# Int8 weight quantization on GpSimd instead of VectorE, in an attention and int8 feed-forward kernel on eight cores

### Which function is being tuned?

```python
x = x + layernorm(attn(layernorm(x)))          # 16 heads of 128, Wq, Wk, Wv, Wo
x = x + layernorm(ffn(layernorm(x)))

def ffn(x, weight, bias):                      # weight: 2048 x 2048 f32
    w_scale = clip(max(abs(weight), axis=1), 1e-08, None) / 127.0
    w_q = clip(round(weight / w_scale), -128, 127).astype(int8)
    x_scale = maximum(max(abs(x), axis=2) / 127.0, 1e-12)
    x_q = clip(round(x / x_scale), -128, 127).astype(int8)
    acc = einsum('bnd,od->bno', x_q.astype(int32), w_q.astype(int32))
    return acc.astype(f32) * x_scale * w_scale + bias
```

### What was edited?

In the weight loop `quant_peel` runs its elementwise operations on GpSimd instead of VectorE, in pieces of 256 columns instead of 512, with work tiles in `bpc` and `oth` instead of `fp0`, `fp1` and `fpu`. The fused last step (add -128, subtract) is two operations on GpSimd. The weight loop always transposes into `psA` and the activation loop into `psB`, where both alternated. The ScalarE copies of a row block follow all of its transposes instead of being interleaved by piece. The absolute maximum, the scales and the activation loop stay on VectorE.

```diff
--- before.py
+++ after.py
@@ -649,42 +649,67 @@
                 dma_out(sc_r2[128 * tt:128 * (tt + 1), sl], ya[t_][:, sl],
                         reads=yk, writes=[K("sc_r2", tt, 2 * h2), K("sc_r2", tt, 2 * h2 + 1)])
 
-    def quant_peel(src_buf, src_keys, rcol, rkey, col, hname_lname, pp):
+    def quant_peel(src_buf, src_keys, rcol, rkey, col, hname_lname, pp,
+                   eng="vector", bufs=None):
         d3 = lnh3 if hname_lname == "lnxh" else lnl3
         ps = psA if pp == 0 else psB
         ps_ = ps3A if pp == 0 else ps3B
         pk = PSa if pp == 0 else PSb
-        for pc in range(4):
-            sl = src_buf[:, 512 * pc:512 * (pc + 1)]
-            ts(fp0[:, :], sl, rcol, 128.5, ALU.mult, ALU.add,
-               reads=list(src_keys) + [rkey], writes=[K("fp0")])
-            vcopy(fp1[:, :], fp0[:, :], reads=[K("fp0")], writes=[K("fp1")])
+        if bufs is None:
+            A, kA, B, kB, U, kU, W_ = fp0, K("fp0"), fp1, K("fp1"), fpu, K("fpu"), 512
+        else:
+            A, kA, B, kB, U, kU, W_ = bufs
+        npc = 2048 // W_
+
+        def tseng(out_ap, in_ap, s1, s2, op0, op1, reads, writes):
+            p.op(eng, lambda e, o=out_ap, i=in_ap, a=s1, b=s2, x=op0, y=op1:
+                 e.tensor_scalar(o, i, a, b, x, y), reads=reads, writes=writes)
+
+        for pc in range(npc):
+            sl = src_buf[:, W_ * pc:W_ * (pc + 1)]
+            Asl, Bsl, Usl = A[:, 0:W_], B[:, 0:W_], U[:, 0:W_]
+            tseng(Asl, sl, rcol, 128.5, ALU.mult, ALU.add,
+                  reads=list(src_keys) + [rkey], writes=[kA])
+            p.op(eng, lambda e, o=Bsl, i=Asl: e.tensor_copy(o, i),
+                 reads=[kA], writes=[kB])
             for hv in PEEL:
-                ts(fpu[:, :], fp1[:, :], hv, hv, ALU.is_ge, ALU.mult,
-                   reads=[K("fp1")], writes=[K("fpu")])
-                vsub(fp1[:, :], fp1[:, :], fpu[:, :],
-                     reads=[K("fp1"), K("fpu")], writes=[K("fp1")])
-            p.op("vector", lambda e, o=fp1[:, :], i=fp0[:, :], i1=fp1[:, :]:
-                 e.scalar_tensor_tensor(o, i, -128.0, i1, ALU.add, ALU.subtract),
-                 reads=[K("fp0"), K("fp1")], writes=[K("fp1")])
-            for j in range(4):
-                tr(ps[:, 512 * pc + 128 * j:512 * pc + 128 * (j + 1)],
-                   fp1[:, 128 * j:128 * (j + 1)], reads=[K("fp1")], writes=[pk[pc]])
-            dh = d3[:, 4 * pc:4 * pc + 4, 128 * col:128 * (col + 1)]
-            hk = [K(hname_lname, 4 * pc + j, col) for j in range(4)]
-            p.op("scalar", lambda e, o=dh, i=ps_[:, 4 * pc:4 * pc + 4, :]:
-                 e.copy(o, i), reads=[pk[pc]], writes=hk)
+                tseng(Usl, Bsl, hv, hv, ALU.is_ge, ALU.mult,
+                      reads=[kB], writes=[kU])
+                p.op(eng, lambda e, o=Bsl, a=Bsl, b=Usl: e.tensor_sub(o, a, b),
+                     reads=[kB, kU], writes=[kB])
+            if eng == "vector":
+                p.op(eng, lambda e, o=Bsl, i=Asl, i1=Bsl:
+                     e.scalar_tensor_tensor(o, i, -128.0, i1, ALU.add, ALU.subtract),
+                     reads=[kA, kB], writes=[kB])
+            else:
+                tseng(Asl, Asl, -128.0, None, ALU.add, ALU.bypass,
+                      reads=[kA], writes=[kA])
+                p.op(eng, lambda e, o=Bsl, a=Asl, b=Bsl: e.tensor_sub(o, a, b),
+                     reads=[kA, kB], writes=[kB])
+            for j in range(W_ // 128):
+                tr(ps[:, W_ * pc + 128 * j:W_ * pc + 128 * (j + 1)],
+                   Bsl[:, 128 * j:128 * (j + 1)], reads=[kB],
+                   writes=[pk[(W_ * pc + 128 * j) // 512]])
+        for bq in range(4):
+            dh = d3[:, 4 * bq:4 * bq + 4, 128 * col:128 * (col + 1)]
+            hk = [K(hname_lname, 4 * bq + j, col) for j in range(4)]
+            p.op("scalar", lambda e, o=dh, i=ps_[:, 4 * bq:4 * bq + 4, :]:
+                 e.copy(o, i), reads=[pk[bq]], writes=hk)
 
     for oc in range(NC_):
         dma_in(wrow[:, :], w_d["wf"][128 * oc:128 * (oc + 1), :], writes=[K("wrow"), K("wrow", 0), K("wrow", 1)])
         wam = st3[:, 48:49]
-        reduce_absmax(wam, wrow[:, :], reads=[K("wrow")], writes=[K("wam")])
+        reduce_absmax(wam, wrow[:, :], reads=[K("wrow", 0), K("wrow", 1)],
+                      writes=[K("wam")])
         wscol = st3[:, oc:oc + 1]
         ts(wscol, wam, 1e-8, 1.0 / 127.0, ALU.max, ALU.mult,
            reads=[K("wam")], writes=[K("ws", oc)])
         wrc = st3[:, 49:50]
         recip(wrc, wscol, reads=[K("ws", oc)], writes=[K("wrc")])
-        quant_peel(wrow, [K("wrow")], wrc, K("wrc"), oc, "lnxl", oc % 2)
+        quant_peel(wrow, [K("wrow", 0), K("wrow", 1)], wrc, K("wrc"), oc,
+                   "lnxl", 0, eng="gpsimd",
+                   bufs=(bpc[:, 0:256], K("bpc"), bpc[:, 256:512], K("bpc2"),
+                         oth[:, 0:256], K("othu"), 256))
         r32_guard(wscol, K("ws", oc), st3[:, 51:52], K("sc51"),
                   st3[:, 52:53], K("sc52"))
 
@@ -712,7 +737,7 @@
            reads=[K("xam")], writes=[K("xs", tt)])
         xrcol = st3[:, 32 + tt:33 + tt]
         recip(xrcol, xscol, reads=[K("xs", tt)], writes=[K("xr", tt)])
-        quant_peel(ptb, [K("ptb")], xrcol, K("xr", tt), tt, "lnxh", tt % 2)
+        quant_peel(ptb, [K("ptb")], xrcol, K("xr", tt), tt, "lnxh", 1)
         xs32col = st[:, 48 + tt:49 + tt]
         vcopy(xs32col, xscol, reads=[K("xs", tt)], writes=[K("xs32", tt)])
         r32_guard(xs32col, K("xs32", tt), st3[:, 53:54], K("sc53"),
```

### Where does the old version spend its time?

One profiled execution on the slowest core, in us unless ns is written; L12 is line 12 of the kernel. 1 busy time (PEld: TensorE's weight loads), 2 busy tenths in 40 slices (PEclk: granted clock), 3 DMA queues, 4 the chain that ended last, 5 costly groups with the idle time before them and its releaser, 6 DMA issues.

```text
span 12176.5 us, 101218 instructions; the slowest of 8 cores (12047.0 to 12176.5 us)
## 1 busy us (share of the span) xinstructions
PE 6746.1 (55%) x32261; PEld 4291.1 (35%) x32261; DVE 4333.5 (36%) x11081; ACT 1909.3 (16%) x3457; POOL 104.8 (1%) x200
## 2 busy tenths in 40 slices
PE   4787777777787777677678776666100000022111
PEld 2445545545545545544544554223000000011000
DVE  3212222212212222222222222111577777765555
ACT  2112212211211211211211222000000000011111
POOL 0000000000000000000000000000000000000000
PEclk6778888887787688788788887888555555566655
DMA  1000000000000000000000001111100000000000
GB/s 66 6 13 8 9 14 10 7 13 14 3 13 14 3 13 14 3 13 14 8 9 13 8 9 68 42 42 42 42 18 17 20 15 18 11 1 28 28 28 28
DMA packets 53209, 224.82 MB, mean 18 GB/s; under 512 B 7344, under 2 KB 7600, under 8 KB 44496
## 3 DMA queue, kind: packets, MB, share of 16 engines
q1 hardware_dynamic: 37264, 167.98, 4.2%
q0 software_dynamic: 15424, 50.36, 1.1%
HBM read 167.96 MB, written 50.35 MB: 18 GB/s over the span
## 4 chain that ended last, share of the span: by engine, by line
PE 49%; DVE 29%; issue 10%; ACT 7%; DMA 4%; DVEq 1%; ACTq 0%; SPq 0%; POOLq 0%; POOL 0%
PE psA L228 22%; PE psB L228 16%; DVE fp L243 6%; PE psB L231 6%; PE psA L231 5%; ACT ptb L239 4%; DVE pbuf L264 4%; DVE fpu L261 4%; DVE st L333 1%; DVEq L127 1%; DVE fp L261 1%; DVE fp L668 1%; ACT fp L269 1%; DVE fp L296 1%; DVE fp L301 1%
## 5 line engine op out<-in xcount | busy, mean ns | idle before, releaser
L228 PE MATMUL psA<-lnxh,wqt 128*128 128x512 bf16 x3072 | 955.6, 388 | 3.9 <-DVE wqt L422 3.7
L228 PE MATMUL psB<-lnxh,wqt 128*128 128x512 bf16 x3072 | 955.9, 388 | 0.0
L228 PE MATMUL psB<-ptb,vtok 128*128 128x128 f32 x4096 | 827.1, 394 | 69.6 <-DVE bpc L235 69.6
L228 PEld LDWEIGHTS psB<-ptb,vtok 128*128 128x128 f32 x4096 | 805.8, 306 | 97.9 <-issue 97.9
L231 PE MATMUL psB<-idf_s,fp 128*128 128x128 f32 x896 | 171.4, 324 | 1067.9 <-DVE fp L668 729.8
L228 PE MATMUL psA<-ptb,vtok 128*128 128x128 f32 x4096 | 718.0, 356 | 75.3 <-DVE bpc L235 75.3
L243 DVE TENSOR_TENSOR fp<-fp,fpu 128x512 f32<-128x512 f32 x1024 | 708.8, 692 | 109.6 <-DVE fpu L261 3.7
L228 PEld LDWEIGHTS psA<-ptb,vtok 128*128 128x128 f32 x4096 | 696.7, 269 | 98.3 <-issue 98.3
L228 PE MATMUL psA<-brow,onesb_s 1*128 1x128 bf16 x512 | 66.1, 255 | 1116.6 <-DVE fp L768 592.8
L231 PE MATMUL psA<-idf_s,fp 128*128 128x128 f32 x384 | 90.2, 380 | 1043.9 <-DVE fp L668 819.3
L231 PE MATMUL psA<-idf_s,pbuf 128*128 128x128 f32 x2048 | 432.2, 384 | 338.9 <-ACT pbuf L272 335.0
(11 more groups left out here) (201 smaller groups left out, 9707.0 us busy)
## 6 DMA issues: line engine op xcount, KB each, us to landing
pbuf<-x SPq DMA_DIRECT2D x16, 1024.0 KB
wrow<-wv SPq DMA_DIRECT2D x32, 512.0 KB
wrow<-wq SPq DMA_DIRECT2D x32, 512.0 KB
wrow<-wk SPq DMA_DIRECT2D x32, 512.0 KB
wrow<-wo SPq DMA_DIRECT2D x16, 1024.0 KB
wrow<-wf SPq DMA_DIRECT2D x16, 1024.0 KB
pbuf<-sc_r SPq DMA_DIRECT2D x16, 1024.0 KB
sc_oh<-oth POOLq DMA_DIRECT2D x64, 128.0 KB, 2.1
```

The lines of the kernel that those rows point to most:

```text
L228: e.matmul(o, l, r, start=a, stop=b), reads=reads, writes=writes)
```

### How long did it take before?

| what | value |
|---|---|
| time, two runs | 12157.13 and 12601.63 us, median 12379.38 us |
| profiled execution, its time | 12178.01 us |
| profiled execution, its span | 12176.5 us, slowest of 8 cores (12047.0 to 12176.5 us) |
| PE busy | 6746.1 us (55%) |
| DVE busy | 4333.5 us (36%) |
| ACT busy | 1909.3 us (16%) |
| POOL (GpSimd) busy | 104.8 us (1%), 200 instructions |

### What did the forecast say?

The prediction took the weight loop as bound by VectorE before and by GpSimd's pace after: a 1520 us loop instead of 933 us adds 590 us to 12178 us, giving 12770 us, range 12480 to 13400 us.

### Faster or slower?

The edit cost 13.5% of the run time.

The changed kernel is slower: the ratio of its time to that of the kernel before is 1.1353, with a 95% interval of 1.1278 to 1.1428. Its profiled execution took 13789.27 us, against 12178.01 us before. The median of all its runs, 14315.84 us against 12590.78 us, also holds executions in which a die had a lower granted clock; the ratio compares executions without that on both sides.

What follows compares the result with a forecast made beforehand.

Steps and rivals of the forecast that it cites:

- No work that VectorE could do meanwhile: Weight loop: next load, maximum and activation loop all wait on GpSimd's work, so the loops stay one after the other.
- One input, 256 columns: 0.37 us: Weight loop on GpSimd: estimated time of each of a piece's 11 one-input operations, from a 128-column memset.
- the forecast loop of 1520 us: Weight loop at GpSimd's pace: 11.9 us a piece, 95 us a block, 1520 us instead of 933 us.
- Two inputs: 0.62 us: Weight loop on GpSimd: each of a piece's 9 two-input operations, 1.6 times 0.37 us by VectorE's ratio.
- 0.11 us of idle before each operation: Weight loop on GpSimd: wait before each of a piece's 20 chained operations, taken from VectorE's idle time.
- The load and maximum hide behind the last piece: Weight loop, between blocks: the next block's load and absolute maximum add no time to GpSimd's 95 us a block.
- The rival on the fast side, every operation at the memset's 0.22 us: Weight loop: 6.6 us a piece, loop 845 us, kernel 12090 us; within 2% had chance 0.07.
- The rival on the slow side, one input as dear as two, for 1000 us or more: Weight loop: one-input operations as slow as two-input ones, with longer waits, add 1000 us or more; no chance of its own.

### Why was the prediction right in direction and wrong in size?

The forecast was 12770 us, in a range of 12480 to 13400 us, from 12178 us: 590 us more. The kernel took 13789 us, 1611 us more.

**The main cause.** The weight loop, which nothing runs beside, went at GpSimd's pace: 161.7 us a block instead of 58.3 us, 103.4 us more, which is 1654 us for 16 blocks. With VectorE put back for these operations, with its fused last step, and all else as changed, a block took 79.3 us. So the engine is worth 82.4 us a block, or 1318 us, and the halved pieces with what came along 21.0 us, or 336 us. On GpSimd the compare takes 1.072 us for 256 columns and on VectorE 0.294 us; at 64 compares a block that is 49.8 of the 82.4 us. The subtraction, 0.667 against 0.425 us, gives 15.5 us, the add of -128, which is an operation of its own on GpSimd alone, 6.9 us; the other operations and longer waits give the rest.

**"No work that VectorE could do meanwhile": right.** The forecast said that the next block's load and maximum and the activation loop all stand behind GpSimd. VectorE was busy for 61 of 2590 us in the weight loop, and the activation loop kept its length, 990.7 us against 990.1. The wait that ended last was another than the forecast had named first, though: VectorE stood 2512 us for the guard of the weight scale, behind ScalarE's copies, and only 8.5 us for a load of the weight buffer. When the loops were merged with the pieces listed in turn, the two loops took 996 us less (2649 us from the first weight maximum to the first product, instead of 3645). That order costs nearly the activation loop's length, but the kernel before had it too: it is why none of GpSimd's work was hidden, not why the time grew. With it mended the kernel still took 12857.7 us against 12067.5 us.

**"One input, 256 columns: 0.37 us": wrong, the step that failed.** It was estimated from a memset of 128 columns (0.205 to 0.223 us), and one price was used for all 11 one-input operations. The copy (0.397 us) and the scaling (0.480 us) were near it. The compare took 1.072 us, and 64 of these a block make 16 x 64 x 0.702 = 719 us of the 1067 us by which the forecast loop of 1520 us was too short (16 x 161.7 = 2587 us). With mult and add in the compare's place, all else the same but the numbers that come out, the step took 0.407 us and a block 119.2 us, 680 us less over the loop: at that price the estimate of 0.37 us would have been near. The price hangs on the operation: neither an f32 output (1.073 us) nor a scalar from a column (1.147 us) made it shorter.

The Trainium skill, GPSIMD Engine Reference, section Performance versus the Vector engine, gives a body of up to two operations as bound by its ports at 1.03 cycles an element; at that page's 1.2 GHz this is an estimate of 0.86 ns a column. The scaling and the copy agree, with 0.84 ns a column between 256 and 512 columns. The compare, with 3.3 ns, and the add of -128, with 2.5 ns, do not, and there the measurement decides.

**"Two inputs: 0.62 us": near.** The subtraction took 0.667 us with its bf16 input, and 0.722 us with two f32 inputs.

**"0.11 us of idle before each operation": low.** GpSimd stood 0.16 us before each compare and 0.15 us before each subtraction. Idle time is 3.2 us a piece, not 2.2 us, some 120 us over the loop.

**"The load and maximum hide behind the last piece": wrong.** The load does, the maximum doesn't. It stands behind the scale's guard, which needs ScalarE, which stands behind the block's last copy. GpSimd waited 94.7 us for it over the 16 blocks. The rest of the gap, some 140 us, is the add of -128 (0.865 us where 0.37 was forecast, 63 us), the subtraction (48 us), and the last subtraction, the scaling and the copy (31 us together).

**The rival on the fast side, every operation at the memset's 0.22 us:** fell. No operation took less than 0.397 us.

**The rival on the slow side, one input as dear as two, for 1000 us or more:** the right side, but its reason did not hold either. The copy and the scaling stayed below the two-input subtraction, and the compare took more than it, which no case of the forecast allowed for.

### What carries over to other kernels?

Before work is moved to an idle engine, follow the buffers and the listed order: here the freed VectorE stood behind the engine that it had been relieved by, first through a guard, and with the loops merged through the one weight buffer (1115 us of waiting). Freed time is worth something only where that is undone, and even then the slower engine's own loop must be shorter than what it replaces: here 2649 us stood against 1991 us. Price each operation by its own kind and not by its number of inputs: a compare on GpSimd was 2.6 times a multiply-add of the same shape. When two loops are merged, list the work of the shared in-order engines (TensorE, ScalarE) by when it comes due, or one loop waits for the other there.

### What did the runs show of the hardware?

- On GpSimd a tensor_scalar of 128 x 256 f32 took 0.407 us with mult and add, and 1.072 us with is_ge and mult, with the same two constants (bf16 output; with f32 output the latter took 1.073 us). VectorE took 0.294 us for the latter. At 512 columns the ratio of the engines was 1926 to 427 ns, 4.5.
- The add of -128, in place and with no second operation, took 0.865 us at 256 columns and 1.505 us at 512 (2.5 ns a column), more than the scaling's two operations. It started without idle time right behind the operation ahead, and why it is slow was not tried.
- A bf16 second input made GpSimd's subtraction shorter, 0.667 us against 0.723 us with f32, at 256 columns.
- In the run with both engines peeling, VectorE's subtraction went from 0.692 to 0.787 us on average and its compare from 0.427 to 0.567 us, GpSimd's compare from 1.072 to 1.109 us. The Trainium skill, SBUF — State Buffer, section Who interferes with whom, has a VectorE instruction with two SBUF inputs contend with a GpSimd instruction that reads SBUF; the longer subtraction agrees. VectorE's compare, with one input, got longer by more, 0.140 against 0.095 us, which that sentence does not cover. VectorE lost about 50 us over 512 subtractions and 72 us over 512 compares, off the path that sets the end; GpSimd lost 93 us, on it.
